# Seven-product (Strassen) form for the attention's values and for r and v of the second feed-forward

### Which function is being tuned?

```python
def ffn(x, W_r, W_k, W_v, mu_r, mu_k):
    x_prev = x shifted by one row, zeros first
    xr = mu_r * x + (1 - mu_r) * x_prev
    xk = mu_k * x + (1 - mu_k) * x_prev
    r = sigmoid(einsum('btc,dc->btd', xr, W_r))
    k = einsum('btc,dc->btd', xk, W_k)
    return r * einsum('btc,dc->btd', square(relu(k)), W_v)

def attention(x, w_q, w_k, w_v, w_o):      # one head, causal
    q, k, v = x @ w_q.T, x @ w_k.T, x @ w_v.T
    return softmax(causal(q @ k.T / sqrt(1024))) @ v @ w_o.T

x = x + 0.5 * ffn(layernorm(x), ...)
x = x + attention(layernorm(x), ...)
x = x + 0.5 * ffn(layernorm(x), ...)       # the same weights again
```

### What does the change do?

A product of two row tiles (256 rows) with a 1024x1024 matrix is taken as a 2x2 by 2x2 block product: A11, A12 are the first tile's lower and upper 512 input channels, A21, A22 those of the second; B11 to B22 are quarters of the weights. Instead of eight block products (32 matmuls of 128x512) it takes seven (28 matmuls), in the Winograd form:

- S1 = A21 + A22, S2 = S1 - A11, S3 = A11 - A21, S4 = A12 - S2; T1 = B12 - B11, T2 = B22 - T1, T3 = B22 - B12, T4 = B21 - T2
- P1 = A11 B11, P2 = A12 B21, P3 = S4 B22, P4 = A22 T4, P5 = S1 T1, P6 = S2 T2, P7 = S3 T3
- C11 = P1 + P2, C12 = P1 + P6 + P5 + P3, C21 = P1 + P6 + P7 + P4, C22 = P1 + P6 + P7 + P5

P1, P6, P7 and P4 accumulate one after another in one PSUM bank; ScalarE copies the bank to SBUF after P1, P6 and P7 (f32, 128x512) before the next is accumulated. P5 and then P3 accumulate in another, P2 has its own. VectorE adds a copied part to P2's bank, to P5's, and to P5's with P3.

It is done for 14 pairs of value tiles (of 32 tiles) and for r and v of blocks NB + 1 to 2 NB - 2 (six blocks, two pairs in each of r and v); in a feed-forward block tile q is paired with tile q + 2. The last block keeps the old form. S sums are VectorE's, once per pair of values and once per block for each of r and v (128x1024 bf16 each); T sums are made once: for the values by VectorE between the evacuations of M, for r and v by GpSimd from the last output of attention on. In v, VectorE scales and adds (0.5 and the part), and GpSimd multiplies with the sigmoid, in halves; one quarter is still gated by VectorE.

```diff
+def value_order():
+    order = [(0, 1), (0, 2), (0, 5), (0, 6), (1, 1), (1, 2), (0, 7), (1, 6), (1, 5), (0, 4), (0, 3), (1, 7)]
+    for q in range(2, PAIRS):
+        order += [(q, 1), (q, 2), (q - 1, 4), (q, 6), (q, 5), (q - 1, 3), (q, 7)]
+    q = PAIRS - 1
+    return order + [("V", 2 * PAIRS), (q, 4), (q, 3)] + [("V", t) for t in range(2 * PAIRS + 1, NT - 1)]
...
+def second_order():
+    order, behind = [], []
+    for n in range(NB + 1, 2 * NB):
+        order += [("k", n, 0), ("k", n, 1)] + behind[:1] + [("k", n, 2)] + behind[1:]
+        order += [("k", n, oc) for oc in range(3, 7)]
+        if n == 2 * NB - 1:
+            return order + [("k", n, 7)]
+        order += [("r", n, 0, 1), ("k", n, 7)] + [("r", n, 0, p) for p in (6, 2, 5, 7)]
+        for (a, i), (b, j) in ((("r", 0), ("r", 1)), (("r", 1), ("v", 0)), (("v", 0), ("v", 1))):
+            order += [(b, n, j, 1), (b, n, j, 2), (a, n, i, 4), (b, n, j, 6), (b, n, j, 5), (a, n, i, 3), (b, n, j, 7)]
+        behind = [("v", n, 1, 4), ("v", n, 1, 3)]
...
+                    put(("W", q, p), {1: 4, 6: 4, 7: 4, 4: 4, 2: 6, 5: 0, 3: 0}[p] + q % 2)
...
+    def pe_product2(e, what, n, q, p):
+        b, f = wait_bank(e, ("W", what, n, q, p))
...
+        for c in range(4):
+            if p == 1:
+                left, right = a[:, c, 128 * q:128 * q + 128], w[:, c, 0:512]
+            elif p == 2:
+                left, right = a[:, 4 + c, 128 * q:128 * q + 128], w[:, 4 + c, 0:512]
+            elif p == 3:
+                left, right = s[:, 3, c, 128 * q:128 * q + 128], w[:, 4 + c, 512:1024]
+            elif p == 4:
+                left, right = a[:, 4 + c, 128 * q + 256:128 * q + 384], t[:, 3, c, :]
+            else:
+                left, right = s[:, p - 5, c, 128 * q:128 * q + 128], t[:, p - 5, c, :]
+            i = e.matmul(bank(b), left, right, start=(p in (1, 2, 5) and c == 0), stop=(c == 3),
+                         skip_group_check=(p in (3, 4, 6, 7)))
+        i.then_inc(f, 1)
...
-        dve_fold(e, "M", M, 5, 16)
+        dve_fold(e, "M", M, 5, 8)
+        e.wait_ge(add_done, NT)
+        dve_sums(e, 0)
+        dve_fold(e, "M", M, 9, 10)
+        dve_weight_sums(e, 1, 0)
+        dve_fold(e, "M", M, 11, 12)
+        dve_weight_sums(e, 1, 2)
+        dve_fold(e, "M", M, 13, 14)
+        dve_sums(e, 1)
+        dve_weight_sums(e, 2, 0)
+        dve_fold(e, "M", M, 15, 16)
+        dve_weight_sums(e, 2, 2)
+        dve_values(e)
...
+    def dve_combine(e, what, n, q, p, of):
+        wait_emptied(e, ("W", what, n, q, of))
+        b, h = wait_filled(e, ("W", what, n, q, p))
+        if what == "v":
+            t = part2[of][q]
+            e.scalar_tensor_tensor(t[:], b, 0.5, t[:], ALU.mult, ALU.add).then_inc(h, 1)
+            return
...
+        e.tensor_add(r_buf(n, m)[:, lo:lo + 512], b, part2[of][q][:]).then_inc(h, 1)
...
+        for key in ORDER2:                                  # dve_ffn2
...
+            if p in (2, 3, 7):
+                dve_combine(e, what, n, q, 5 if p == 7 else p, {2: 1, 3: 6, 7: 7}[p])
+            elif p == 4 and what == "v":
+                dve_half_gate(e, n, q)
+            at = (what, q, p)
+            if at == ("r", 0, 2):
+                dve_xk(e, n + 1, 0, 2)
+            elif at == ("r", 0, 7):
+                dve_xk(e, n + 1, 2, 4)
+            elif at == ("r", 1, 2):
+                dve_sums2(e, "v", n)
+            elif at == ("r", 0, 3):
+                dve_xk(e, n + 1, 4, 6)
+            elif at == ("v", 0, 2):
+                dve_xk(e, n + 1, 6, 8)
+            elif at == ("v", 0, 7):
+                dve_xr(e, n + 1, 0, 2)
+            elif at == ("v", 0, 3):
+                dve_xr(e, n + 1, 2, 4)
+            elif at == ("v", 1, 3):
+                dve_xr(e, n + 1, 4, 8)
+                if n + 2 < 2 * NB:
+                    dve_sums2(e, "r", n + 1)
+                    dve_diff_all(e, n + 2)
...
+    def pool_gated(e, n, q):
+        k, u = n - NB - 1, 6 * (n - NB - 1) + 3 * q
+        r, r2 = r_buf(n, q), r_buf(n, q + 2)
+        e.wait_ge(sig_done, 4 * k + 2 * q + 2)
+        wait_emptied(e, ("W", "v", n, q, 2))
+        e.tensor_tensor(r[:, 0:512], r[:, 0:512], part2[1][q][:], ALU.mult).then_inc(mul_done, 1)
...
+        pool_sum(e, n, q + 2, 4 * n + 2 * q)
...
+            if p in (1, 6, 7):                              # act_ffn2
+                act_part(e, what, n, q, p)
+            elif p == 4 and what == "r":
+                act_half_gate(e, n, q)
+            at = (what, q, p)
+            if at == ("r", 1, 6):
+                act_sigmoid(e, n, 0, 5)
+            elif at == ("r", 1, 7):
+                act_sigmoid(e, n, 0, 3)
+            elif at == ("v", 0, 6):
+                act_sigmoid(e, n, 1, 5)
+            elif at == ("v", 1, 1):
+                act_sigmoid(e, n, 1, 3)
```

More of the change, by code:

```diff
@@ L144, in fill_plan @@
             continue
-        if n >= 2:
+        if n == NB + 1:
+            for key in ORDER2:
+                if key[0] == "k":
+                    put(key, (late if n == key[1] else (2, 3, 6, 0, 4, 7, 5, 1))[key[2]])
+                else:
+                    what, m, q, p = key
+                    put(("W", what, m, q, p), {1: 4, 6: 4, 7: 4, 4: 4, 2: 6, 5: 0, 3: 0}[p] + q)
+        if NB < n < 2 * NB - 1:
+            continue
+        if 2 <= n < NB:
             for oc in range(8):
@@ L827, in pe_values, with pe_product @@
                              m3[:, c, 512 * h:512 * h + 512], start=(c == 0), stop=(c == 7))
+        i.then_inc(f, 1)
+    def pe_product(e, q, p):
+        t = 2 * q
+        b, f = wait_bank(e, ("W", q, p))
+        m3 = c3(M, 1024)
+        lo, hi = 128 * (t % 4), 128 * (t % 4) + 128
+        if p == 1:
+            for k in range(2):
+                e.wait_ge(kT_ld[k], 16 * (q + 1))
+        if q == 0:
+            if p in (1, 2, 3):
+                for k in {1: range(4), 2: range(4, 8), 3: range(12, 16)}[p]:
+                    wait_emptied(e, ("M", k))
+            else:
+                e.wait_ge(t_done, {5: 2, 7: 6, 6: 7, 4: 8}[p])
+        if p in (5, 6, 7, 3):
+            e.wait_ge(s_done, 4 * q + {5: 1, 6: 2, 7: 3, 3: 4}[p])
+        for c in range(4):
+            if p == 1:
+                a, m = K[:, t // 4, c, lo:hi], m3[:, c, 0:512]
+            elif p == 2:
+                a, m = K[:, t // 4, 4 + c, lo:hi], m3[:, 4 + c, 0:512]
+            elif p == 3:
+                a, m = sm[q % 2][:, 3, c, :], m3[:, 4 + c, 512:1024]
+            elif p == 4:
+                a, m = K[:, t // 4, 4 + c, lo + 128:hi + 128], tm[:, 3, c, :]
+            else:
+                a, m = sm[q % 2][:, p - 5, c, :], tm[:, p - 5, c, :]
+            i = e.matmul(bank(b), a, m, start=(p in (1, 2, 5) and c == 0), stop=(c == 3),
+                         skip_group_check=(p in (3, 4, 6, 7)))
         i.then_inc(f, 1)
@@ L859, in pe_output @@
         if i == NT - 1:
+            for k in (3, 4, 5):
+                wait_emptied(e, ("W", PAIRS - 1, k))
             for t in range(NT - 4, NT):
@@ L882, in pe_program @@
         pe_fold(e, "M", gv, go, g_ld["v"], g_ld["o"])
-        for t in range(NT - 1):
-            pe_values(e, t)
+        for q, p in VORDER:
+            if q == "V":
+                pe_values(e, p)
+            else:
+                pe_product(e, q, p)
         pe_fold(e, "A", gq, gk, g_ld["q"], g_ld["k"])
@@ L901, in pe_program @@
                 pe_v(e, NB, i)
-        for n in range(NB + 1, 2 * NB):
-            pe_ffn(e, n)
+        for key in ORDER2:
+            if key[0] == "k":
+                pe_k(e, key[1], key[2])
+            else:
+                pe_product2(e, *key)
+        pe_rv(e, 2 * NB - 1)
+    def pe_product2(e, what, n, q, p):
+        b, f = wait_bank(e, ("W", what, n, q, p))
+        k = n - NB - 1
+        if q == 0 and p == 1:
+            if what == "r":
+                e.wait_ge(xr_done, 8 * n + 8)
+            else:
+                e.wait_ge(sq_done, 8 * n + 8)
+        if k == 0 and q == 0 and p in (4, 5, 6, 7):
+            e.wait_ge(t_done, sums_before(what) + {5: 1, 7: 2, 6: 3, 4: 4}[p])
+        if q == 0 and p in (3, 5, 6, 7):
+            e.wait_ge(s_done, sums_before(what, n) + {5: 1, 6: 2, 7: 3, 3: 4}[p])
+        a = c3(F2["xr"][n % 2] if what == "r" else F2["relu"])
+        w = c3(F2["w" + what], 1024)
+        t, s = t2[what], s2[what]
+        for c in range(4):
+            if p == 1:
+                left, right = a[:, c, 128 * q:128 * q + 128], w[:, c, 0:512]
+            elif p == 2:
+                left, right = a[:, 4 + c, 128 * q:128 * q + 128], w[:, 4 + c, 0:512]
+            elif p == 3:
+                left, right = s[:, 3, c, 128 * q:128 * q + 128], w[:, 4 + c, 512:1024]
+            elif p == 4:
+                left, right = a[:, 4 + c, 128 * q + 256:128 * q + 384], t[:, 3, c, :]
+            else:
+                left, right = s[:, p - 5, c, 128 * q:128 * q + 128], t[:, p - 5, c, :]
```

(144 more changed lines are left out.)

94 lines of the change are left out of this document (78 added, 16 removed).

### Where does the old version spend its time?

One profiled execution on the slowest core, in us unless ns is written; L12 is line 12 of the kernel. 1 busy time (PEld: TensorE's weight loads), 2 busy tenths in 40 slices (PEclk: granted clock), 3 DMA queues, 4 the chain that ended last, 5 costly groups with the idle time before them and its releaser, 6 DMA issues.

```text
span 1436.0 us, 20491 instructions; the slowest of 8 cores (1432.9 to 1436.0 us)
## 1 busy us (share of the span) xinstructions
PE 1406.2 (98%) x6656; PEld 645.3 (45%) x6656; DVE 682.5 (48%) x1283; ACT 530.1 (37%) x863; POOL 367.7 (26%) x450
## 2 busy tenths in 40 slices
PE   4999999999999999999999999999999999999998
PEld 2444444444444444444444444444444444444443
DVE  5777888862300015334424435354467645544442
ACT  4636554545222224232332233332335423333322
POOL 5065555534300000001101101011234332322331
PEclk9999999999999999999999999999999999999999
DMA  9876657528730002444334524556597643444431
GB/s 198 158 191 162 161 149 175 144 62 163 149 56 0 1 0 48 90 116 96 85 93 96 126 68 109 125 131 140 127 186 236 180 138 111 119 133 148 147 105 71
DMA packets 205512, 172.12 MB, mean 120 GB/s; under 512 B 170448, under 2 KB 170448, under 8 KB 205408
## 3 DMA queue, kind: packets, MB, share of 16 engines
q1 hardware_dynamic: 179632, 92.05, 28.2%
q0 software_dynamic: 25312, 78.66, 20.1%
q10 hardware_dynamic: 464, 0.11, 0.0%
HBM read 92.38 MB, written 58.75 MB: 105 GB/s over the span
## 4 chain that ended last, share of the span: by engine, by line
PE 91%; DVE 4%; issue 1%; DMA 1%; POOL 1%; ACT 1%; SPq 0%; DVEq 0%; POOLq 0%; ACTq 0%
PE ps L850 15%; PE ps L869 15%; PE ps L697 14%; PE ps L704 14%; PE ps L691 13%; PE ps L838 8%; PE ps L826 8%; PE ps L813 4%; DMA xs<-x 1%; DVE xr L941 1%; DVE bn L913 1%; DVE xk L941 1%; ACT xn L1195 0%; DVE r L1037 0%; DVE xr L932 0%
## 5 line engine op out<-in xcount | busy, mean ns | idle before, releaser
L869 PE MATMUL ps<-V,pT 128*128 128x512 bf16 x1056 | 233.1, 379 | 0.0
L850 PE MATMUL ps<-K,Q 128*128 128x512 bf16 (+3 forms) x1152 | 233.1, 361 | 0.0
L691 PE MATMUL ps<-xk,wk 128*128 128x512 bf16 x1024 | 226.7, 381 | 5.0 <-DVE xk L941 3.8
L697 PE MATMUL ps<-wr,xr 128*128 128x512 bf16 x1024 | 226.1, 379 | 0.0
L704 PE MATMUL ps<-wv,relu 128*128 128x512 bf16 x1008 | 222.8, 379 | 2.1 <-DVE r L1037 1.6
L1332 ACT ACTIVATE pc<-ps,nmax 128x512 bf16<-128x512 f32 (+1 forms) x144 | 93.6, 651 | 272.7 <-DVE nmax L1106 187.5
L850 PEld LDWEIGHTS ps<-K,Q 128*128 128x128 bf16 x1152 | 110.5, 98 | 122.2
L691 PEld LDWEIGHTS ps<-xk,wk 128*128 128x128 bf16 x1024 | 100.1, 98 | 126.8 <-issue 9.0
L869 PEld LDWEIGHTS ps<-V,pT 128*128 128x128 bf16 x1056 | 102.3, 98 | 120.8 <-issue 0.3
L697 PEld LDWEIGHTS ps<-wr,xr 128*128 128x128 bf16 x1024 | 100.1, 98 | 120.9
L704 PEld LDWEIGHTS ps<-wv,relu 128*128 128x128 bf16 x1008 | 98.4, 98 | 121.8 <-issue 3.5
(11 more groups left out here) (73 smaller groups left out, 1100.5 us busy)
## 6 DMA issues: line engine op xcount, KB each, us to landing
x<-S_x SPq DMA_DIRECT2D x64, 512.0 KB, 4.4
xs<-x SPq DMA_DIRECT2D x32, 512.0 KB, 5.1
S_x<-xs POOLq DMA_DIRECT2D x32, 512.0 KB, 3.7
S_x<-x POOLq DMA_DIRECT2D x32, 512.0 KB, 4.6
out<-x POOLq DMA_DIRECT2D x30, 512.0 KB, 3.2
S_n<-xn POOLq DMA_DIRECT2D x32, 256.0 KB, 5.9
wk<-wk POOLq DMA_DIRECT2D x16, 256.0 KB, 8.0
wr<-wr POOLq DMA_DIRECT2D x16, 256.0 KB, 11.4
```

Of the source, the lines that this page charges most:

```text
L691: return e.matmul(bank(b), c3(F["wk"], 1024)[:, c, 128 * oc:128 * oc + 128], c3(xk_buf(n))[:, c, :], start=(c == 0), stop=(c == 7))
L697: t = e.matmul(bank(b + h), c3(F["xr"][n % 2])[:, c, 128 * m:128 * m + 128], c3(F["wr"], 1024)[:, c, 512 * h:512 * h + 512], start=(c == 0 ...
L850: t = e.matmul(bank(p)[:, 0:w], q3[:, k, 128 * (i % 4):128 * (i % 4) + 128], K[:, c, k, 0:w], start=(k == 0), stop=(k == 7 and c < len(wid ...
L869: t = e.matmul(bank(p + h), c3(pT[g % RING], 128)[:, j, :], V[:, 4 * c + j, 512 * h:512 * h + 512], start=(a == 0 and j == 0), stop=(a == ...
```

### How fast was the old version?

| | before |
|---|---|
| median of 3 runs | 1437.95 us |
| span of the profiled execution | 1436.0 us (slowest of 8 cores, 1432.9 to 1436.0) |
| PE (TensorE matmul) busy | 1406.2 us, 98%, 6656 matmuls |
| DVE (VectorE) busy | 682.5 us, 48% |
| ACT (ScalarE) busy | 530.1 us, 37% |
| POOL (GpSimd) busy | 367.7 us, 26% |
| share of PE in the chain of waits that ended last | 91% |
| granted TensorE clock, mean by core | 0.999 to 1.000 |

### What was expected?

TensorE was taken to bound both changed stretches: 1438 - 32.5 saved + 9.5 of waits and unhidden starts = 1415 us, or 1412 us with part of the waits hidden; 8 in 10 between 1405 and 1424 us.

### Did it help?

New time over old: 1.0122, so slower.

| | before | after |
|---|---|---|
| median | 1437.93 us (1437.23 to 1441.42) | 1456.35 us (1455.07 upward) |
| ratio, 95% interval | | 1.0122 (1.0106 to 1.0139) |
| span of the profiled execution | 1436.0 us | 1453.3 us |

The change made the kernel 1.2% slower; 1412 us was forecast.

The account below looks back on a forecast made before the run.

Parts of the forecast that it names:

- TensorE bounds the kernel: Values and second feed-forward: TensorE is busy for all of 73 us and 40 us, so matmuls saved shorten the end directly.
- 152 matmuls fewer: 14 value pairs and 6 x 4 pairs in r and v: 28 instead of 32 matmuls each, saving 32.5 us.
- The weight sums behind the last fold group: Values: an unhidden start, about 2.5 us ahead of the third kind of product.
- VectorE's own pieces: Feed-forward block: half-wide PSUM operations about 0.65 us, activation sums about 0.6 us each; VectorE about 30 us in all.
- The clash with GpSimd: Feed-forward block: where GpSimd adds, a VectorE mix takes 1.01 us instead of 0.75; up to 34 us of VectorE allowed.
- A sigmoid that waits for a late sum of VectorE: Feed-forward blocks: ScalarE's full sigmoid may hold a product up by about 1 us a block, 5 us in all.
- The weight sums on GpSimd: Joint of attention and feed-forward: 8 sums of about 4.8 us delay the adds that free r's buffers, about 2 us.
- The strongest way to the slower side: Feed-forward: the GpSimd clash pushes VectorE past TensorE's pace, 6 us a block, about 1443 us; slower was given 0.05.
- The rival: Set up for the experiments: VectorE has too much to do, in a fixed order, for TensorE's pace; no chance given.

### Why was the prediction wrong?

The main cause: in the seven-product form GpSimd and VectorE work on SBUF tensors at the same time, and a VectorE instruction that reads both inputs from SBUF and begins while GpSimd computes is held until GpSimd's instruction ends: 37 of 38 such in the changed kernel's trace ended 0.55 to 0.56 us behind it. VectorE, forecast at 30 us of a 37.7 us block, was busy for 38.3 us of 43.0, and became what TensorE waits for. With GpSimd's multiplies and adds cut to 16 columns (most of the gating and of the residual add left out), and nothing changed on VectorE or TensorE, it was busy for 26.8 us, the block took 38.14 us and the kernel 1430.4 us instead of 1455.5; with the multiplies alone cut, 1429.9 us. With the sums of weight quarters for r and v moved from GpSimd to VectorE alone, which removes the clash at the joint of attention and feed-forward, the kernel took 1430.7 us, all its work kept. Those are two losses of about 25 us each, and together they are more than the whole gain. Added up, 1455.5 - 24.8 - 25.6 = 1405.1 us, and TensorE's saving taken from the old time is 1437.9 - 30.7 = 1407.2 us, so nothing large is left unexplained; both are sums, as no kernel with both losses gone entirely was run. The nearest, with the weight sums and the multiplies both moved to VectorE, does all the work and took 1422.9 us, 1.0% less than the kernel before; its blocks still took 41.0 us.

Point by point:

- *TensorE bounds the kernel, and 152 matmuls fewer at 0.214 us save 32.5 us.* The first half held for the kernel before, and the saving is real: the values alone in the new form gained 10.9 us, and six blocks that TensorE paces at 38.14 us instead of 41.44 would gain 19.8, together 30.7. But in the second feed-forward TensorE no longer bounded the changed kernel.
- *The weight sums behind the last fold group hold the start of the values up by about 2.5 us.* The size was right (2.7 us), the cause another: the sums of the values were done at 394.0 us, but ScalarE's first copy, which the bank needed, began only at 394.7, since ScalarE first waits for the last turned input tiles; its row in the timeline shows 5.40 us of idle before it, ended by the DMA that writes K.
- *VectorE's own pieces: half-wide PSUM operations 0.65 us, sums of activation quarters 0.6 us, together 30 us a block.* The sizes were right: 0.68 to 0.69 us each. With GpSimd's instructions narrow VectorE was busy for 26.8 us, as neighbours overlap a little and busy time counts the overlap once.
- *The clash with GpSimd takes a mix from 0.75 to 1.01 us, so VectorE needs at most 34 us and stays under TensorE's pace.* This is the step that failed. The effect was named, but a mean was read as the price of one clash. In the kernel before, the one mix of eight that met an add took 2.83 us and the others 0.75 (the row below this list), which makes a mean of 1.01: a clash costs up to the length of GpSimd's instruction, and what counts is how many there are. With 20.5 instead of 12 us of GpSimd in a block, xr took 1.79 us on average and the stretching was 11.5 us, not 4. The blocks lasted 43.0 us, nearly 5 us each above TensorE's pace. With the multiplies alone made narrow the whole loss came back, though the adds still stretched xr to 0.98 us: 30.4 us fit under 38, 38.3 do not.
- *A sigmoid that waits for a late sum of VectorE holds a product up by 1 us a block, 5 us in all.* It was not what the blocks lost. With GpSimd's multiplies and adds narrow TensorE waited for nothing from the second block on; in the changed kernel its waits for ScalarE's copies from 1050 us on came to 4.7 us, 2.4 of them in the first block.
- *The weight sums on GpSimd cost about 2 us at the joint, because the adds behind them free r's buffers late.* This step failed too: the mechanism was the wrong one and the size was off by a factor of ten. The sums' own length was forecast well (4.8 us; measured 4.05 to 5.95), but not that they would stretch the difference from 2.3 to 6.0 us and eight xk mixes from 6 to 20.9 us, for which TensorE stood idle for 14.7 us, ran at half clock behind it and had a first block of 44.1 us. Moving the sums gave back 24.8 us; the wait was gone and the first block took 36.6 us.
- *The strongest way to the slower side: GpSimd's clash pushes VectorE past TensorE's pace, 1443 us.* It was this way for about half of the loss: a block took 43.0 us, nearly 5 above TensorE's pace. The other half, the same clash at the joint, stood in no way that was forecast. It was given 0.05, because the block was judged by sums of busy time that were taken as independent.

The row of xr's mixes in one block of the kernel before (shortest, median and longest in ns, first and last start):

```profile
L941 DVE SCALAR_TENSOR_TENSOR xr<-xr,mu_sb,xnf x8: 741/746/2835, 1242.9 to 1252.3; 128x512 bf16<-128x512 bf16 x8
```

The rival, that VectorE merely has too much to do, is refuted as the main cause: the list that ran at 43.0 us a block ran at 38.14 with GpSimd made light, and with the six multiplies added to VectorE the kernel became 11.4 us faster. It is right in a smaller sense: with them a block took 41.0 us, so VectorE's reserve in the new form is small.

The Trainium skill, page "SBUF — State Buffer", section "Who interferes with whom", states that "A DVE instruction with two SBUF inputs contends with a GpSimd instruction that reads SBUF", that one with at most one SBUF input, outside its two-port modes, does not, and that whoever comes second is blocked until the first is done rather than slowed. The traces agree on all three: mixes and sums on SBUF went up to several times their length (a mix of 0.75 us to 4.53 beside the weight sums), operations with one input in PSUM stayed at 0.68 to 0.69 us in the same blocks, and with the multiplies on VectorE, one that met an add of 2.34 us took 2.41 us instead of 0.69 and ended 0.55 us behind it.

### What carries over to other kernels?

Before work is moved to GpSimd to relieve VectorE, count which of VectorE's instructions read both inputs from SBUF in that stretch, and budget VectorE as its own work plus a good part of GpSimd's time, not the two apart: here it was 11.5 us of stretching for 18.2 us of GpSimd's multiplies and adds in a block. Look at the longest instruction of a group and not only at its mean: the old profile's mean of 1.01 us was seven mixes of 0.75 us and one of 2.83. Look at where in the order long GpSimd instructions fall: eight sums that were harmless by their length cost 25 us because the input of the next block was being mixed just then, and nothing when VectorE made them in a gap of its own. And stretching has a threshold: it costs nothing until the in-order engine falls behind the pace of the bounding one, and from there on all of it counts.

### What did the runs show that I had not expected?

- Equal GpSimd work stretched VectorE unequally: four adds per block (9.4 to 9.8 us) cost 3.6 us with the multiplies made narrow on GpSimd and 7.7 us with the multiplies on VectorE. The traces show why: in the first, three instructions of VectorE a block were held (1.29, about 1.9 and 2.59 us instead of 0.69 to 0.75), in the second four (two multiplies of 2.41 us and two mixes of 2.93 to 3.05). It depends on how many instructions meet an add, and how early in it. The two mixes began up to 0.13 us before the add and were held all the same.
- GpSimd was held as well. Its 128x512 f32 multiplies took 1.27 us, or 1.64 where they began 0.23 us behind the start of a mix of VectorE. With the weight sums moved to VectorE, one add that began 0.43 us behind the start of VectorE's long difference took 4.07 us instead of 2.35.
- After a wait of 2.73 us in one block (TensorE resumed at 1205.85 us) the granted clock fell to its lower level for a while (a mean of 0.78 from 1204 to 1208 us and 0.79 in the 4 us behind); after one of 2.61 us in the next block (resumed at 1248.68 us) it stayed at 1.00. Three of the five steady blocks had a mean of 0.96, two had 1.00, at the same 43 us, since VectorE set the pace in both.
